# Both parts of the turned tokens of seven odd blocks: stored in the front stage, loaded in the output stage

**Profile.** One profiled execution on the slowest core, in us unless ns is written; L12 is line 12 of the kernel. 1 busy time (PEld: TensorE's weight loads), 2 busy tenths in 40 slices (PEclk: granted clock), 3 DMA queues, 4 the chain that ended last, 5 costly groups with the idle time before them and its releaser, 6 DMA issues.

```text
span 1274.5 us, 26393 instructions
## 1 busy us (share of the span) xinstructions
PE 1257.9 (99%) x10265; PEld 1046.5 (82%) x10265; DVE 938.8 (74%) x1880; ACT 625.1 (49%) x1296; POOL 784.6 (62%) x658
## 2 busy tenths in 40 slices
PE   8999999999999999999999999999999999999999
PEld 4666677888888888888888887889999989899998
DVE  7999876777675666566665657997777775777786
ACT  5999974334444343333433334444334332655554
POOL 3888845345454476566765656566666655578774
PEclk9999999999999999999999999999999999999999
DMA  8575439443444444445444445564454446787784
GB/s 287 193 262 206 182 144 205 157 142 128 148 157 152 147 139 146 132 145 171 132 129 153 146 140 172 194 172 88 109 93 90 96 83 129 234 278 250 258 277 147
DMA packets 121580, 210.60 MB, mean 165 GB/s; under 512 B 18545, under 2 KB 92017, under 8 KB 113137
## 3 DMA queue, kind: packets, MB, share of 16 engines
q1 hardware_dynamic: 108304, 191.64, 46.1%
q0 software_dynamic: 12288, 17.05, 7.9%
q10 hardware_dynamic: 864, 0.24, 0.1%
HBM read 140.99 MB, written 67.90 MB: 164 GB/s over the span
## 4 chain that ended last, share of the span: by engine, by line
PE 69%; POOL 9%; DVE 7%; DMA 6%; ACT 5%; issue 3%; SPq 1%; POOLq 0%; ACTq 0%; DVEq 0%
PE ps L1250 18%; PE ps L1589 9%; PE ps L1846 9%; PE ps L2069 7%; PE ps L2048 7%; DMA y_dram<-yb 4%; PE ps L1305 4%; PE ps L1374 3%; PE ps L1386 2%; PE ps L1337 2%; ACT decay L1217 2%; PE ps L1320 2%; PE ps L679 2%; PE ps L1354 2%; POOL acc L558 1%
## 5 line engine op out<-in xcount | busy, mean ns | idle before, releaser
L1217 ACT ACTIVATE decay<-tap,ncum 128x128 f32<-128x128 f32 x344 | 105.9, 392 | 145.6 <-POOL tap L1130 141.0
L1048 DVE TENSOR_TENSOR yb<-ps,yb 128x256 f32<-128x256 f32 x128 | 48.5, 420 | 155.0 <-PE ps L1386 151.8
L1774 POOL DMA_INDIRECT ffn_dram<-ob,idx x64 | 110.0, 1718 | 81.6 <-DVE ob L1693 67.3
L1808 ACT ACTIVATE mid<-ps,b_up 128x512 f32<-128x512 f32 x96 | 66.1, 691 | 155.1 <-PE ps L1589 141.7
L1159 POOL TENSOR_SCALAR yb<-x,dcol 128x512 f32<-128x512 f32 x64 | 49.8, 780 | 140.7 <-DMA y_dram<-yb 101.4
L1136 POOL TENSOR_TENSOR x_lo<-x,x_hi 128x512 fp32r<-128x512 f32 x56 | 74.4, 1329 | 81.2 <-ACT x_hi L1203 81.1
L1147 POOL TENSOR_TENSOR c_dec<-cT,ecum_row 128x512 f32<-128x512 f32 x64 | 87.6, 1370 | 38.3 <-PE ps L1386 28.0
L1250 PE MATMUL ps<-x_hi,w_hi_c 128*128 128x512 f32 x240 | 99.6, 415 | 0.0
L1250 PE MATMUL ps<-x_hi,w_hi_b 128*128 128x512 f32 x240 | 99.5, 415 | 0.0
L1931 POOL TENSOR_SCALAR yc<-yc,gn_scale,gn_shift 128x512 f32<-128x512 f32 x56 | 90.4, 1626 | 12.7 <-DMA yc<-y_dram 12.7
L1250 PE MATMUL ps<-x_lo,w_hi_c 128*128 128x512 f32 x240 | 94.3, 393 | 0.0
(11 more groups left out here) (321 smaller groups left out, 4034.4 us busy)
## 6 DMA issues: line engine op xcount, KB each, us to landing
tap<-cum_dram SPq DMA_DIRECT2D x43, 512.0 KB, 5.4
x_dram<-x SPq DMA_DIRECT2D x16, 1024.0 KB, 5.1
x<-x_dram SPq DMA_DIRECT2D x16, 1024.0 KB, 5.7
ecum_row<-ecum_dram SPq DMA_DIRECT2D x128, 128.0 KB, 3.0
y_dram<-yb SPq DMA_DIRECT2D x16, 1024.0 KB, 7.7
yc<-y_dram SPq DMA_DIRECT2D x16, 1024.0 KB, 5.5
cum_row<-cum_dram SPq DMA_DIRECT2D x21, 512.0 KB, 5.1
rows_dram<-xn SPq DMA_DIRECT2D x16, 512.0 KB, 3.0
```

The lines of the kernel that those rows point to most:

```text
L1217: n = nc.scalar.activation(decay[g % 2][:, h, :], cum_row[g % NR][:, h, :], ACT.Exp, bias=t.ncum[:, g, h:h + 1])
L1774: pool.indirect_dma_start(out=t.ffn_dram, out_offset=bass.IndirectOffsetOnAxis(ap=t.idx[:, e, h * HC + c:h * HC + c + 1], axis=0), in_=ob[ ...
```

**Old kernel.**

| what | value |
|---|---|
| time, median of 3 (lowest, highest) | 1274.71 us (1273.58, 1275.45) |
| profiled execution, its time | 1276.31 us |
| profiled execution, its span | 1274.5 us |
| busy PE, DVE, ACT, POOL | 99%, 74%, 49%, 62% |
| granted TensorE clock, mean | 0.999 |
| moved by DMA | 210.60 MB, mean 165 GB/s |
| load of yc in the output stage, 1024.0 KB, issue to landing, median | 5.5 us |
| load of the normed tokens there, 512.0 KB, the same | 6.5 us |

**Computes.**

```python
def reference(x, Wx, Wz, conv_w, conv_b, Wb, Wc, Wdt, b_dt, log_a, d_param, gn_w, gn_b, Wout,
              Wr, br, W_up, b_up, W_down, b_down):
    xn = layernorm(x)                                   # x: 2 x 4096 x 256, float32
    # recurrent branch, INNER = 512, 8 heads, state 64
    xs = silu(causal_conv(xn @ Wx.T, conv_w) + conv_b)  # 4 taps
    z = xn @ Wz.T
    b, c, dt = xs @ Wb.T, xs @ Wc.T, softplus(xs @ Wdt.T + b_dt)
    # state = exp(dt * a) * state + dt * b (x) xs;  y_t = c . state, for each token in turn
    y = ssd_scan(xs, b, c, dt, -exp(log_a)) + d_param * xs
    yn = (y - mean) / sqrt(var + EPS) * gn_w + gn_b     # mean and var over tokens and head channels
    s = (yn * silu(z)) @ Wout.T
    # expert branch: each of 8 experts takes the 1024 tokens with its highest gates
    gates = softmax(xn @ Wr + br)
    G, idx = top_k(gates.T, 1024)
    mid = silu(xn[idx] @ W_up[group] + b_up)
    ffn = scatter_add(zeros, idx, G * (mid @ W_down + b_down))
    return x + s * silu(ffn)
```

**Patch.**

`kept(b)` is true for the odd blocks from 3 on: 3, 5, 7, 9, 11, 13, 15. For these, front stores both parts (2 x 512 KB) to a new DRAM tensor, after the store of x2 of block b - 2; the next writers of those buffers wait until the store has landed. In the output stage `turn`, `xn_hi` and `xn_lo` are not called for these blocks; SyncE loads both parts instead of the normed tokens, once z of block b - 2 is done. The normed tokens are still stored in front, since the experts gather them. The counts that the other blocks wait for are adapted. Two semaphores of front, for the identity and for wx, become one, so that the first turn also waits for wx.

```diff
--- before.py
+++ after.py
@@ -60,6 +60,10 @@
         assert self.BPB * CH == self.NT // 2 and self.B == 2 and BITS <= self.BPB * CH <= 32
         assert self.LW & (self.LW - 1) == 0 and self.BPB % 2 == 0 and self.E == 8 and self.GS == 2
 
+    def kept(self, b):
+
+        return b % 2 == 1 and b >= 3
+
 
 class Tiles:
     pass
@@ -122,8 +126,8 @@
         a_pos = sb("r_a_pos", [P, 1, 8])
         top, esum, einv = (a[:, :].unsqueeze(2) for a in (inv, rstd, nmr))
 
-        cst_loaded, ident_loaded, wx_loaded, small_loaded, late_loaded, half_loaded = (
-            sem(f"a_{n}_loaded") for n in ("cst", "ident", "wx", "small", "late", "half"))
+        cst_loaded, ident_wx_loaded, small_loaded, late_loaded, half_loaded = (
+            sem(f"a_{n}_loaded") for n in ("cst", "ident_wx", "small", "late", "half"))
         x_loaded = [sem(f"a_x_loaded{i}") for i in range(NX)]
         wx_hi_done, wx_lo_done = sem("a_wx_hi"), sem("a_wx_lo")
         stat_done, var_done, dev_done, inv_done, norm_step = (
@@ -159,6 +163,9 @@
 
             at = ROOT_AT[g - EARLY]
             return root_t[(at // 2 + 1) % 2] if at % 2 == 0 else (var, sq)
+
+        def parts_stored_before(b):
+            return 32 * sum(s.kept(i) for i in range(b))
 
         def group_of(b):
             return [lo <= b < hi for lo, hi in GROUPS].index(True)
@@ -247,6 +254,8 @@
                                     ALU.mult, ALU.add).then_inc(norm_step if c < CH - 1 else xn_ready, 1)
 
             def lo_part(b, k):
+                if b >= 2 and k == 0 and s.kept(b - 2):
+                    dve.wait_ge(t.parts_stored, parts_stored_before(b - 1))
                 dve.wait_ge(xn_hi_ready, KT * b + k + 1)
                 v.tensor_tensor(xn_lo[b % 2][:, k, :], ps_t[k][:, :], xn_hi[b % 2][:, k, :].bitcast(F32),
                                 ALU.subtract).then_inc(xn_lo_ready, 1)
@@ -402,7 +411,7 @@
         def _(act):
             act.wait_ge(norm_step, 1)
             nc.scalar.activation(warm[:, 1:2], warm[:, 0:1], ACT.Sqrt)
-            act.dma_start(t.ident, ins["const"][:, C_ID:C_ID + P]).then_inc(ident_loaded, 16)
+            act.dma_start(t.ident, ins["const"][:, C_ID:C_ID + P]).then_inc(ident_wx_loaded, 16)
             for dst, src in smalls:
                 act.dma_start(dst, src).then_inc(small_loaded, 16)
 
@@ -430,6 +439,8 @@
                 act.wait_ge(xnT_ready, KT * b + k + 1)
                 if b >= 2:
                     act.wait_ge(thin_ready, b - 1)
+                if b >= 2 and k == 0 and s.kept(b - 2):
+                    act.wait_ge(t.parts_stored, parts_stored_before(b - 1))
                 nc.scalar.activation(xn_hi[b % 2][:, k, :], ps_t[k][:, :], ACT.Copy).then_inc(xn_hi_ready, 1)
 
             def split(b, m):
@@ -456,7 +467,7 @@
                 nc.scalar.activation(dt_q, ps_thin[p % 2][:, :], ACT.Copy).then_inc(thin_out, 1)
 
             deviation(0)
-            act.wait_ge(wx_loaded, 16)
+            act.wait_ge(ident_wx_loaded, 32)
             for k in range(KT):
                 nc.scalar.activation(wx_hi[:, k, :], wx[:, k, :], ACT.Copy).then_inc(wx_hi_done, 1)
             for k in range(KT):
@@ -683,7 +694,7 @@
 
             pe.wait_ge(norm_step, 1)
             keep_busy(WARM)
-            pe.wait_ge(ident_loaded, 16)
+            pe.wait_ge(ident_wx_loaded, 32)
             first_turn()
             keep_busy(WARM_HI)
             for b in range(-1, NB - 1):
@@ -745,6 +756,12 @@
                 sp.wait_ge(xn_ready, b + 1)
                 sp.dma_start(t.xn_blk[b], xn[b % 2][:, :, :]).then_inc(xn_stored[b % 2], 16)
 
+            def store_parts(b):
+
+                sp.wait_ge(xn_lo_ready, KT * (b + 1))
+                for i, part in enumerate((xn_hi, xn_lo)):
+                    sp.dma_start(t.parts_dram[b // 2, i], part[b % 2][:, :, :].bitcast(F32)).then_inc(t.parts_stored, 16)
+
             def load_w(i):
                 n, k = w_part(i)
                 if i >= 2:
@@ -754,7 +771,7 @@
 
             sp.dma_start(xin[0][:, 0:2, :], x_blk[0][:, 0:2, :]).then_inc(x_loaded[0], 16)
             sp.dma_start(xin[0][:, 2:CH, :], x_blk[0][:, 2:CH, :]).then_inc(half_loaded, 16)
-            sp.dma_start(wx[:, :, :], ins["wx"].rearrange("(k p) n -> p k n", p=P)).then_inc(wx_loaded, 16)
+            sp.dma_start(wx[:, :, :], ins["wx"].rearrange("(k p) n -> p k n", p=P)).then_inc(ident_wx_loaded, 16)
             sp.wait_ge(half_loaded, 16)
             load_x(1)
             sp.dma_start(t.cst[:, C_ID + P:C_END], ins["const"][:, C_ID + P:C_END]).then_inc(cst_loaded, 16)
@@ -775,6 +792,8 @@
                     store_xn(b + 3)
                 sp.wait_ge(x2_ready, MT * (b + 1))
                 sp.dma_start(t.x2_dram[b], x2[b % 2][:, :, :]).then_inc(x2_stored[b % 2], 16)
+                if b + 2 < NB and s.kept(b + 2):
+                    store_parts(b + 2)
                 if 2 <= b < NW:
                     load_w(b)
                 if b == X0_LOAD:
@@ -786,6 +805,7 @@
                     sp.dma_start(x2[b % 2][:, :, :], t.x2_dram[b % 2]).then_inc(x2_back[b % 2], 16)
             for p in range(2):
                 sp.wait_ge(xn_stored[p], 16 * (NB // 2))
+            sp.wait_ge(t.parts_stored, parts_stored_before(NB))
         t.front_steps, t.front_vec, t.front_sca, t.rowsT = steps, vec, sca, rowsT
 
 
@@ -1899,6 +1919,10 @@
     o.xnT_ready, o.xn_hi_ready, o.xn_lo_ready, o.z_ready, o.normed = (
         sem(f"c_{n}") for n in ("xnT", "xnh", "xnl", "z", "normed"))
 
+    def turned(b):
+
+        return sum(not s.kept(i) for i in range(b + 1))
+
     def turn(pe, b):
         p = b % 2
         pe.wait_ge(o.xn_loaded[p], 16 * (b // 2 + 1))
@@ -1906,7 +1930,7 @@
             pe.wait_ge(x.xg_lo_ready, KT * NU)
         for k in range(KT):
             if b:
-                pe.wait_ge(o.xn_lo_ready, KT * (b - 1) + k + 1)
+                pe.wait_ge(o.xn_lo_ready, KT * (turned(b) - 2) + k + 1)
             for c in range(CH):
                 mm = pe.transpose(o.ps_t[k][:, c * P:(c + 1) * P], o.xn[p][:, c, k * P:(k + 1) * P], t.ident)
             mm.then_inc(o.xnT_ready, 1)
@@ -1915,12 +1939,12 @@
         if b >= 2:
             act.wait_ge(o.z_ready, MT * (b - 1))
         for k in range(KT):
-            act.wait_ge(o.xnT_ready, KT * b + k + 1)
+            act.wait_ge(o.xnT_ready, KT * (turned(b) - 1) + k + 1)
             nc.scalar.activation(o.xn_hi_[b % 2][:, k, :], o.ps_t[k][:, :], ACT.Copy).then_inc(o.xn_hi_ready, 1)
 
     def xn_lo(dve, b):
         for k in range(KT):
-            dve.wait_ge(o.xn_hi_ready, KT * b + k + 1)
+            dve.wait_ge(o.xn_hi_ready, KT * (turned(b) - 1) + k + 1)
             nc.vector.tensor_tensor(o.xn_lo_[b % 2][:, k, :], o.ps_t[k][:, :], o.xn_hi_[b % 2][:, k, :].bitcast(F32),
                                     ALU.subtract).then_inc(o.xn_lo_ready, 1)
 
@@ -1931,7 +1955,7 @@
             engine.tensor_scalar(o.yc[p][:, m, :], o.yc[p][:, m, :], t.scale[:, bt, m:m + 1],
                                  t.shift[:, bt, m:m + 1], ALU.mult, ALU.add).then_inc(o.normed, 1)
 
-    o.turn, o.xn_hi, o.xn_lo, o.group_norm = turn, xn_hi, xn_lo, group_norm
+    o.turn, o.xn_hi, o.xn_lo, o.group_norm, o.turned = turn, xn_hi, xn_lo, group_norm, turned
     return o
 
 
@@ -1953,6 +1977,10 @@
         sem(f"c_{n}") for n in ("zs", "gate", "gated", "hi", "lo", "mm", "mul", "sum"))
     last_sum = sem("c_last_sum")
     out_stored = [sem(f"c_out{i}") for i in range(2)]
+
+    def parts_loaded(b):
+
+        return 16 + 32 * (b // 2)
 
     @block.vector
     def _(dve):
@@ -1977,7 +2005,7 @@
             p = b % 2
             if b + 1 < NB:
                 gate_parts(b + 1)
-            if b + 2 < NB:
+            if b + 2 < NB and not s.kept(b + 2):
                 o.xn_lo(dve, b + 2)
             dve.wait_ge(gate_ready, b + 1)
             if b >= 2:
@@ -2035,7 +2063,10 @@
     def _(pe):
         def project_z(b):
             p = b % 2
-            pe.wait_ge(xn_lo_ready, KT * (b + 1))
+            if s.kept(b):
+                pe.wait_ge(o.xn_loaded[1], parts_loaded(b))
+            else:
+                pe.wait_ge(xn_lo_ready, KT * o.turned(b))
             if b == 0:
                 pe.wait_ge(o.w_lo, 2)
                 pe.wait_ge(x.mid_ready, FT * NU)
@@ -2075,6 +2106,11 @@
     def _(sp):
         def load_xn(b):
             sp.dma_start(xn[b % 2][:, :, :], t.xn_blk[b]).then_inc(o.xn_loaded[b % 2], 16)
+
+        def load_parts(b):
+            sp.wait_ge(z_ready, MT * (b - 1))
+            for i, part in enumerate((xn_hi, xn_lo)):
+                sp.dma_start(part[1][:, :, :].bitcast(F32), t.parts_dram[b // 2, i]).then_inc(o.xn_loaded[1], 16)
 
         def load_y(b):
             sp.dma_start(yc[b % 2][:, :, :], t.y_dram[b]).then_inc(o.y_loaded[b % 2], 16)
@@ -2113,8 +2149,11 @@
         load_y(2)
         for b in range(NB - 1):
             if b + 3 < NB:
-                sp.wait_ge(xnT_ready, KT * (b + 2))
-                load_xn(b + 3)
```

(7 more changed lines are left out.)

**Estimate beforehand.** TensorE was taken to bound the output stage, where the change acts. 1274.7 - 6.1 (seven turns) + 0.5 (waiting in front) = 1269.1 us, 8 times in 10 within 1267.0 to 1273.0 us.

**After the run.** The edit hardly moved the run time (-0.42%).

| what | before | after |
|---|---|---|
| time, median of 6 each, same chip | 1274.15 us (1273.18 to 1275.45) | 1268.67 us (1268.33 to 1269.89) |
| ratio, 95% interval | | 0.9958 (0.9945 to 0.9971) |
| profiled execution, its time | 1276.31 us | 1269.83 us |
| profiled execution, its span | 1274.5 us | 1267.8 us |
| moved by DMA | 210.60 MB | 221.60 MB |

The account below looks back on a forecast made before the run.

Parts of the forecast that it names:

- the chain of the output stage is TensorE alone: Output stage: TensorE alone is the chain of waits, 12.04 us a block without a gap; a dropped turn shortens it.
- a turn is worth its whole 0.87 us: Output stage: each of seven dropped turns shortens the chain by 0.87 us, 6.1 us in all.
- the copies and subtractions which go with a turn bring nothing: Output stage: dropped ScalarE copies and VectorE subtractions were off the chain, engines 10.28 and 15.25 us busy of 20; no gain.
- TensorE would not wait for the 1 MB of parts: Output stage: the 1 MB load lands in 5.5 us, perhaps 10, with 17.7 us until z needs it; no wait.
- the output stage would run at a DMA share of about 0.9: Output stage: two blocks move some 7 MB in 23.2 us, a DMA share of about 0.9, full but not over.
- the yc transfer, issued behind the parts, would come later: Output stage: yc comes some microseconds later and eats slack of GpSimd, 14.36 us busy of 20.
- the stores in front cost 0.5 us: Front: seven added 1 MB stores cause little waiting, as buffers are written again two blocks later; 0.5 us in all, an estimate.
- the strongest way to a slower kernel: Front: stores hold up buffers or SyncE's queue 1.5 us or more a kept block, 10.5 us, ending at 1279 us; slower 0.05.
- The stretch that was read as the fullest of front: Front: DMA share 0.83 in the fullest stretch, with ScalarE busy 19.78 us of 20, where seven 1 MB stores are added.
- the first turn would not suffer from waiting for wx as well: Start of the kernel: wx has landed at 7.28 us and the first turn runs at 8.65 us; costs nothing.

**Why the prediction was right.**

The main cause of the outcome is TensorE's time: in the output stage this engine worked without a gap, and each of the seven turns that the change drops had taken about 0.8 us of it. 7 x 0.79 = 5.5 us is the whole of the measured gain, from 1274.15 to 1268.67 us. With only the turns put back into the changed kernel, their result unused, it took 1274.81 us against 1274.24 us of the kernel before, and its output stage 192.10 us against 192.08 us.

- That the chain of the output stage is TensorE alone, and so a turn that isn't made shortens it: right. The stage went from 192.08 to 186.56 us.
- That a turn is worth its whole 0.87 us, 6.1 us in all: the direction and the mechanism were right, the size a little high. The kernel with four kept blocks shortened the stage by 3.17 us, that with seven by 5.52 us, 0.79 us each. The piece that follows takes a little of it back: an output product that starts directly after z shows 5.76 us in the chain, one after a turn 5.70 us, 0.06 of the missing 0.08 us.
- That the copies and subtractions which go with a turn bring nothing: right. With them put back and the turns left out, the output stage was 186.51 us, that of the changed kernel 186.56 us.
- That TensorE would not wait for the 1 MB of parts: right. They landed at most 7.9 us after their issue, and 17.8 us lay between the z that frees the buffers and the z that reads them.
- That the output stage would run at a DMA share of about 0.9: it ran at 0.86, at 294 GB/s, so a little emptier than said.
- That the yc transfer, issued behind the parts, would come later and use slack of GpSimd: right. From its issue to its landing it took 5.8 us in the median, 5.5 us before, and GpSimd waited 20.5 us for it in all, 12.7 us before; TensorE waited for none of it.
- That the stores in front cost 0.5 us: too high, and it made up for most of the too large gain. With the seven stores in front and the output stage as before, the kernel took 1274.38 us against 1274.24 us, ratio 1.0002 (0.9992 to 1.0011), which can't be told from nothing. The hold-up that was named as the strongest way to a slower kernel, 1.5 us or more for each stored block, did not come. The stores landed within 8.0 us, and their buffers were written again only two blocks later. The stretch that was read as the fullest of front, 60 to 80 us at a DMA share of 0.83, is so only behind the first 20 us, which ran at 0.90 before the change; no parts are stored that early (the first at 48.1 us), so nothing hangs on it.
- That the first turn would not suffer from waiting for wx as well: right. wx landed ahead of 7.21 us, the turn ran at 8.56 us, as early as before.

That the predicted 1269.1 us stood so near 1268.67 us is in part luck. The two wrong sizes, 6.1 in place of 5.5 us and 0.5 in place of about 0.1 us, nearly cancel: from the median of six, 1274.15 us, the same terms give 1268.55 us. The remaining difference is the time that the sum started from, 1274.7 us, a median of three executions and 0.55 us above that of six.

The Trainium skill, "TensorE: Matmul & The Clock Gate", section on the back-to-back issue gap, gives about 81 ns for each pair of weight load and matmul of 128 columns in a stream; eight of them would be 0.65 us and seven turns 4.5 us, an estimate from that page. Here the measurement decides: a dropped turn gave 0.79 us, 99 ns for each of its eight transposes.

**What to carry to other kernels.**

Where one engine works without a gap, take the change of the pitch of its loop (the time from one block to the next) as the value of a dropped piece. Here it was 0.79 us, a little less than the piece's own 0.87 us in the chain, and the 16.4 us of work that went with the seven pieces on engines with slack counted nothing. Work of such an engine could be bought with traffic: between the freeing of a buffer and its next use lay 17.8 us, and the loads landed within 7.9 us. Check both figures first, in the stage that loads and in the stage that stores; how small the window may become was not tried here. When two profiled spans differ by more than the medians do, cut them at a point that the change doesn't touch: here 1.2 of 6.7 us had come about before the changed stage began.

**What the runs showed of the hardware that was not expected.**

The scaling of yc on GpSimd had a mean of 1626 ns before and 1519 ns after, though its instructions are the same. The groups of the kernel before, of the kernel after, of the one with seven stores in front alone, and of the one with the copies and subtractions put back (busy us, mean ns, idle before):

```profile
L1931 POOL TENSOR_SCALAR yc<-yc,gn_scale,gn_shift 128x512 f32<-128x512 f32 x56 | 90.4, 1626 | 12.7 <-DMA yc<-y_dram 12.7
```

```profile
L1955 POOL TENSOR_SCALAR yc<-yc,gn_scale,gn_shift 128x512 f32<-128x512 f32 x56 | 84.5, 1519 | 20.5 <-DMA yc<-y_dram 20.5
```

```profile
L1959 POOL TENSOR_SCALAR yc<-yc,gn_scale,gn_shift 128x512 f32<-128x512 f32 x56 | 91.1, 1639 | 11.8 <-DMA yc<-y_dram 11.7
```

```profile
L1963 POOL TENSOR_SCALAR yc<-yc,gn_scale,gn_shift 128x512 f32<-128x512 f32 x56 | 83.1, 1496 | 22.3 <-DMA yc<-y_dram 22.3
```

It is slow where the output stage loads the normed tokens for all blocks (1626, 1639 ns) and faster where it loads the parts for seven (1519, 1496, and 1540 with the turns put back), whether VectorE makes the subtractions or not; with four such blocks it took 1545 ns. In the faster ones GpSimd waits longer for yc (18.6 to 22.3 us against 12.7 and 11.8 us), so a scaling starts later.

What it runs beside goes with its length. The timeline of the kernel before, a block that waited for yc and the next one that didn't; L1924 is the subtraction, which reads PSUM and one SBUF operand, L1967 and L1972 read two SBUF operands:

```profile
1093.95 3.15 POOL L1931 TENSOR_SCALAR yc<-yc,gn_scale,gn_shift 128x512 f32<-128x512 f32 x4 [10.79 <-DMA yc<-y_dram]
1094.09 1.28 DVE L1924 TENSOR_TENSOR c_xn_lo<-ps,c_xn_hi 128x512 fp32r<-128x512 f32 x2
...
1100.86 6.83 POOL L1931 TENSOR_SCALAR yc<-yc,gn_scale,gn_shift 128x512 f32<-128x512 f32 x4
...
1104.25 1.10 DVE L1967 TENSOR_TENSOR yc<-yc,zs 128x512 f32<-128x512 f32 x1
1105.27 1.78 DVE L1972 TENSOR_TENSOR gl<-yc,gh 128x512 fp32r<-128x512 f32 x2
```

Four scalings took 3.15 us once VectorE had gone over to the subtractions, and 6.83 us beside its work on two SBUF operands. Taken one by one, the scalings that meet none of that work took 758 to 778 ns in all six traces. Among them are five of the kernel with the subtractions put back that ran beside a subtraction for 559 to 712 ns, and took 763 to 770 ns. Those of the kernel before at 1100.86, 1102.57 and 1104.80 us, which meet the two-operand work for 94% of their length or more, took 1732, 2238 and 1718 ns. The mean time that a scaling spends beside it orders the six kernels as their mean lengths do, from 1198 and 1496 ns to 1392 and 1639 ns, though a long scaling also meets more of it by being long. The Trainium skill, "GPSIMD Engine Reference", Specifications, says that GpSimd shares its SBUF interfaces with VectorE and is hindered by VectorE instructions with two SBUF inputs. The trace agrees. None of it reached the time, as GpSimd was off the chain.

Eight transposes of the kernel before are shown with a median of 272 ns each (row below: min, median, max ns; first and last start us), 2.2 us together, and take 0.87 us of the chain; only 0.79 us came back when they were dropped. The length of one record on TensorE is not what its removal is worth.

```profile
L1911 PE MATMUL ps<-cst,c_xn x128: 270/272/276, 1063.1 to 1248.5; 128*128 128x128 f32 x128
```
